# A fused GNN kernel: the edge pass selects four items in every six groups instead of four in twelve, and ScalarE makes half of the one-hots

## The chip, the cores and the metric

One core of one Trainium2 chip runs the whole program in one launch. The metric is the device time of one execution in microseconds; the median of several executions stands for a kernel.

## The reference

Four graph layers follow each other on 6250 nodes with 64 features and 206250 edges, which come sorted by destination. The change lies in the first layer, L0, which is below; L1 (two attention rounds), L2 and L3 (sums over edges with 16 and 32 relation types) come after it and gather rows in the same way.

```python
h = jnp.maximum(_layernorm(x, axis=-1), 0.0)
# L0, n nodes
incoming_norm = _segment_softmax(edge_weight, dst, n)
outgoing_norm = _segment_softmax(edge_weight, src, n)
norm = jnp.sqrt(incoming_norm * outgoing_norm)
x = x + jax.ops.segment_sum(norm[:, None] * h[src], dst, num_segments=n)
# then L1 (twice), L2 and L3 on the new x
```

So for every edge the row `h[src]` has to be fetched, multiplied by the edge's factor, and added to the row of `dst`.

## The kernel before, in words

**Tiling.** The edges are sorted into bins of destination nodes, and each bin is filled up to whole *items* of 128 edges (one edge per partition). Six items (`ITEMS`) are a *group*; there are 277 groups, in a ring of six slots (`RING`). There are 49 blocks of 128 nodes (`NB`).

**The edge pass** (`p_edge`) computes L0. All five engines walk through the 277 groups in the same order; each engine has its own list of steps per group, and semaphores tie them together. The program is unrolled, so the order is that of the code.

- GpSimd (POOL), `gather`: one indirect DMA per item fetches 128 rows of `tables[0]` from HBM into `rows`. It starts group g when the messages of group g-6 have been made (`msg_made`).
- VectorE (DVE), per group: `one_hots` of the next group (which edge belongs to which node of a block), `messages` (rows times factor, once the gathers have landed), `direct_sums` (adds the finished sums of the group two before into `acc`), and `pick` (below). Every sixth group, on average, a block of 128 nodes is finished in a few small steps, between which ScalarE (ACT) takes square roots.
- TensorE (PE), per group: `sums_per_node` opens a PSUM area with one matmul on zeros (`opened`) and runs the float32 matmuls that add the messages of each node; then `pick`.

**Picking.** The last item of some groups isn't gathered. Its 128 rows are *selected* on TensorE instead: the source table lies in SBUF as three bf16 parts (`pick_hm`, `pick_low`), block by block, and a one-hot matrix (which of the 128 nodes of block b is the source of which edge) times these parts, summed over all 49 blocks, gives the rows. A batch is four such items (`PICKED`) side by side, 512 columns:

- PE, `spread_nodes`: eight matmuls put the source numbers of the batch into PSUM (`p_nodes`), the same on all partitions.
- DVE, `pick`: for each block b, one comparison of `p_nodes` with `node_col[:, b]` (node number of this partition in block b) writes one one-hot of 128x512 into one of eight buffers (`pick_hots`, `HOTS`).
- PE, `pick`: per block, four pairs of matmuls (128 and 64 columns) on that one-hot; `pick_hot_used` counts the blocks done.
- ACT copies the finished parts from PSUM (`pick_parts`), DVE adds them up to `pick_rows`, and `messages` of the groups that have a picked item reads them.

A batch is spread over a window of `WINDOW` groups: before, twelve groups with four or five blocks each (`pick_cut`), and one picked item in every third group. Batch n is selected in window n and used in the next one. With 277 groups there are 21 batches, 84 picked items.

SyncE (SP) waits for the last `pick_hot_used` before it loads the first two pieces of `locals_` over the table parts; the next pass needs these pieces.

Of the kernel before, what the change touches and what calls it, by code (L numbers as in the profile page):

```python
# [25 lines left out]
WINDOW = 12  # L26
PICKED = 4
NORM_EPS = 1e-12
# [4 lines left out]
class Plan:  # L33


    def __init__(self, nodes, edges, rel_a, rel_b, bases):
        self.nodes, self.edges = nodes, edges
        self.rel_a, self.rel_b, self.bases = rel_a, rel_b, bases
        self.blocks = -(-nodes // P)
        self.last = nodes - (self.blocks - 1) * P  # L40
        self.lanes, self.cols = P, -(-edges // P)
        self.full, self.left = edges // self.cols, edges % self.cols
        self.stage = max(c for c in range(1, 27) if self.cols % (2 * c) == 0)
        self.stages = self.cols // (2 * self.stage)
# [12 lines left out]


        self.loops = (self.groups - RING) // RING - 1
        self.loops -= 2 + self.loops % 2  # L60
        first = RING * (self.loops + 1)
        for r in range(self.loops):
            assert self.whole_by(r) <= RING * (r + 1)
        self.rest, at = {}, 0
        for r in range(self.loops, self.blocks - 2):
            at = max(self.whole_by(r) - first, at, self.groups - first - 3 if r == self.blocks - 3 else 0)
            for k, later in enumerate((0, 1, 1, 2, 2, 2)):
                self.rest.setdefault(at + later, []).append((r, k))
            at += 3
        assert at <= self.groups - first  # L70
        self.ends_last = range(self.blocks - 2, self.blocks)

        self.stride = WINDOW // PICKED
        self.first_pick = WINDOW + self.stride
        self.batches = (self.groups - self.first_pick) // WINDOW
        self.picks = self.batches * PICKED
        assert self.first_pick + self.stride * self.picks <= self.groups

    def pick_of(self, g):

        k, off = divmod(g - self.first_pick, self.stride)
        return k if off == 0 and 0 <= k < self.picks else None
# [30 lines left out]
def gnn_program(nc, x, src, dst, type_a, type_b, weight, beta, w_a, basis, coeff, w_self, bias, out):  # L113
# [19 lines left out]
    with ctx:  # L133
# [160 lines left out]
        HOTS = 8  # L294
        flat_hots = hot_t.rearrange("p s j e -> p (s j e)")
# [3 lines left out]
        high_digit, low_digit = words[:, 256:256 + pl.picks], words[:, 384:384 + pl.picks]  # L299
        node_col = words[:, 512:512 + 2 * NB].bitcast(F32)  # L300
        ident_128 = words[:, 640:640 + P]
        assert 2 * pl.picks <= 256 and 2 * NB <= 128 and pl.picks <= 128
# [104 lines left out]
        pick_hot_made, pick_hot_used = sem("pick_hot_made"), sem("pick_hot_used")  # L407
# [338 lines left out]
        def _(act):  # L746
# [20 lines left out]
            def work(ps_):  # L767
# [95 lines left out]

                def pick(at):
                    batch, u, _ = pick_cut(at)
                    if u == 0 and 0 < batch <= pl.batches:
# [3 lines left out]
                        nc.scalar.copy(pick_parts, p_picked).then_inc(picks_kept, 1)  # L870

# [8 lines left out]
                if ps_.kind == EDGE:  # L880
                    steps.append((0, pick))
# [38 lines left out]
        def _(dve):  # L920
# [277 lines left out]
            def work(ps_):  # L1198
# [76 lines left out]
                def messages(at):  # L1275
# [4 lines left out]
                    else:  # L1280
# [6 lines left out]
                        if k is not None:  # L1287
                            v.tensor_tensor(to[:, 0:ITEMS - 1, 0:D], rows[:, at.slot, 0:ITEMS - 1, 0:D],
                                            factor[:, 0:ITEMS - 1].unsqueeze(2).to_broadcast([P, ITEMS - 1, D]), ALU.mult)
                            k = k % PICKED  # L1290
# [228 lines left out]
            v.tensor_scalar(node_col, iota[:, 0:NB], float(P), lane[:, 0:1], ALU.mult, ALU.add)  # L1519
            v.tensor_scalar(ident_128, iota[:, 0:P], lane[:, 0:1], float(P), ALU.is_equal, ALU.mult)  # L1520
# [3 lines left out]
            picked = pdi[:, pl.first_pick * ITEMS + ITEMS - 1::pl.stride * ITEMS, 0][:, 0:pl.picks]  # L1524
            link(v.tensor_scalar(digit_i, picked, 7, None, ALU.arith_shift_right))
            link(v.tensor_copy(high_digit, digit_i))
            link(v.tensor_scalar(digit_i, picked, 127, None, ALU.bitwise_and))
            v.tensor_copy(low_digit, digit_i).then_inc(digits_made, 1)
# [23 lines left out]
        def _(pe):  # L1552
# [92 lines left out]
            def work(ps_):  # L1645
# [111 lines left out]
                def pick(at):  # L1757
                    batch, u, cut = pick_cut(at)
                    for b in cut:
                        n = batch * NB + b  # L1760
                        pe.wait_ge(pick_hot_made, n + 1)
# [10 lines left out]
                    if u == WINDOW - 4 and batch + 1 < pl.batches:  # L1772
# [62 lines left out]
```

## Time and profile before

| | us |
|---|---|
| median of 3 runs | 12644.72 (12621.05 to 12648.49) |
| profiled execution, its own time | 12623.37 |
| its span, first to last instruction | 12621.1 |
| edge pass, first to last gather | 1976.6 (from 2180.3 to 4156.9) |
| granted TensorE clock, mean of the span | 0.524 |

The profile is of one execution. Spans are in microseconds from the first instruction. An engine's busy time leaves out its waits, and for GpSimd also the time between two DMA instructions, which appears as idle time released by "issue". The granted TensorE clock is given as a share of 2.4 GHz and has two levels here, 0.5 and 1; a stretch with a number between them saw both.

### The profile page before, as it was taken

The numbers are of one execution on the slowest core, as the hardware profiler recorded it, in microseconds if no ns is written. First come the engines' busy times: TensorE is split into PE (matmuls) and PEld (weight loads), VectorE is DVE, ScalarE is ACT, GpSimd is POOL, SyncE is SP. The second block draws the span as 40 slices with busy tenths as digits, with TensorE's granted clock in tenths as the row PEclk, the third lists the DMA queues.
The fourth block names the chain that finished last, engine by engine and source line by source line (L and its number), as shares of the span: only waits on it lengthen the run. The fifth ranks groups of instructions, "written<-read, shape, count | busy, mean of one in ns | idle before, by whom it ended". The sixth has DMA issues, their size and how long they took to land. (4 is left out here: it accounts for less than half of the span.)

```text
span 12621.1 us, 139938 instructions
## 1 busy us (share of the span) xinstructions
PE 7641.7 (61%) x43234; PEld 6487.3 (51%) x43308; DVE 6685.7 (53%) x14351; ACT 2518.4 (20%) x5840; POOL 9347.9 (74%) x9849
## 2 busy tenths in 40 slices
PE   8430000777776788888788888865555554444444
PEld 2230000666665677777788888863333343333333
DVE  6991000777776678888788888852222222222221
ACT  0000000000000455555455555530000000000000
POOL 5777777777777677777677777767777776777777
PEclk5555555666666555555555555555555555555555
DMA  1001000111111322222322222232222222111112
GB/s 37 5 6 20 5 5 24 33 28 28 28 28 36 45 55 55 55 55 55 49 62 66 66 66 66 65 48 50 51 50 50 50 52 43 27 27 27 27 27 26
DMA packets 427683, 504.42 MB, mean 40 GB/s; under 512 B 234528, under 2 KB 244384, under 8 KB 415040
## 3 DMA queue, kind: packets, MB, share of 16 engines
q0 software_dynamic: 314816, 276.83, 15.3%
q1 hardware_dynamic: 97874, 214.09, 5.0%
q8 instruction: 383, 6.28, 0.2%
q10 hardware_dynamic: 14316, 4.81, 0.2%
q14 instruction: 294, 2.41, 0.1%
HBM read 394.74 MB, written 94.54 MB: 39 GB/s over the span
## 5 line engine op out<-in xcount | busy, mean ns | idle before, releaser
L730 POOL DMA_INDIRECT Z<-table,pd x4902 | 4626.2, 944 | 1570.2 <-issue 1487.2
L1708 PE MATMUL ps<-Z 128*128 128x65 f32 x9972 | 2206.5, 404 | 2682.5 <-DMA Z<-table_b,pd 1198.3
L1708 PEld LDWEIGHTS ps<-Z 128*128 128x128 f32 x9972 | 2069.6, 313 | 2985.5 <-issue 2351.8
L1214 DVE TENSOR_TENSOR Z<-ps,pd 128x768 f32<-128x768 f32 x831 | 794.0, 956 | 2833.9 <-PE ps L1708 2822.4
L703 POOL DMA_INDIRECT bins_dst<-slot_d x1612 | 1581.7, 981 | 590.6 <-issue 488.7
L730 POOL DMA_INDIRECT Z<-table_a,pd x1662 | 1568.5, 944 | 554.0 <-issue 548.2
L730 POOL DMA_INDIRECT Z<-table_b,pd x1662 | 1568.1, 944 | 542.5 <-issue 508.0
L1691 PE MATMUL ps<-Z 128*128 128x65 f32 x6648 | 1525.7, 417 | 246.2 <-DVE Z L1294 237.3
L1657 PE MATMUL ps<-pay_d,hot 128*128 x6648 | 1555.5, 424 | 129.3 <-issue 104.9
L1691 PEld LDWEIGHTS ps<-Z 128*128 128x128 f32 x6648 | 1467.9, 331 | 315.9 <-issue 293.3
L1657 PEld LDWEIGHTS ps<-pay_d,hot 128*128 128x128 f32 x6648 | 1463.3, 330 | 243.9 <-issue 242.7
L1804 PE MATMUL ps<-ident,pd 128*128 128x128 f32 (+1 forms) x13 | 3.9, 441 | 1241.9 <-DMA pd<-bins_dst 1239.5
L1461 DVE TENSOR_SCALAR hot_t<-ps,hot_score 128x512 bf16<-128x512 f32 x1029 | 699.1, 742 | 0.0
L1769 PE MATMUL ps<-pay_d,hot_t 128*128 128x128 bf16 x4116 | 650.8, 281 | 8.3
L1804 PEld LDWEIGHTS ps<-ident,pd 128*128 128x128 f32 (+1 forms) x13 | 2.4, 225 | 1243.4 <-issue 1239.9
L1770 PE MATMUL ps<-pads,hot_t 128*128 128x64 bf16 x4116 | 635.5, 245 | 0.0
L1223 DVE TENSOR_TENSOR prod<-Z,ps 128x384 f32<-128x384 f32 x554 | 306.1, 552 | 561.7 <-DMA Z<-table,pd 545.9
L1769 PEld LDWEIGHTS ps<-pay_d,hot_t 128*128 128x128 bf16 x4116 | 576.5, 142 | 35.5 <-DVE hot_t L1461 19.2
L1515 DVE CAST pay_d<-Z 128x3136 bf16<-128x3136 f32 x1 | 3.4, 3419 | 1095.8 <-DMA slot_d<-pay_d 1095.8
L1211 DVE TENSOR_TENSOR Z<-ps,pd 128x768 f32<-128x768 f32 x554 | 527.6, 952 | 56.5 <-PE ps L1691 55.8
L1241 DVE TENSOR_TENSOR hot_score<-Z,ps 128x768 bf16<-128x768 f32 x554 | 528.4, 954 | 19.1
L1246 DVE TENSOR_REDUCE ps<-ps 128x6 f32<-128x768 f32 x554 | 531.0, 958 | 0.0
(310 smaller groups left out, 10354.5 us busy)
## 6 DMA issues: line engine op xcount, KB each, us to landing
pay_d<-locals_ SPq DMA_DIRECT2D x92, 1152.0 KB
Z<-table,pd POOLq DMA_INDIRECT x4902
table_b<-pay_d SPq DMA_DIRECT2D x192, 256.0 KB, 2.4
Z<-table_a,pd POOLq DMA_INDIRECT x1662
Z<-table_b,pd POOLq DMA_INDIRECT x1662
bins_dst<-slot_d POOLq DMA_INDIRECT x1612, 2.1
table_a<-kept SPq DMA_DIRECT2D x94, 256.0 KB
slot_d<-pay_d SPq DMA_DIRECT2D x62, 91.0 KB, 1.9
```

Of the source, the lines that this page charges most:

```text
L703: nc.gpsimd.indirect_dma_start(bins_dst, bass.IndirectOffsetOnAxis(ap=slot_d[0:LANES, s, c, FIELDS:FIELDS + 1], axis=0), slot_d[0:LANES, s ...
L730: nc.gpsimd.indirect_dma_start(rows[:, at.slot, j, 0:width], None, ps_.table, bass.IndirectOffsetOnAxis(ap=pdi[:, g * ITEMS + j, ps_.colum ...
L1211: v.tensor_tensor(hot_f[:, at.three, :, :], every, nodes, ALU.is_equal).then_inc(hot_f_made, 1)
L1214: v.tensor_tensor(hot_d[:, at.three, :, :], every, nodes, ALU.is_equal).then_inc(hot_f_made, 1)
L1241: v.tensor_tensor(hot_score[:, at.two, :, :], hot_f[:, at.three, :, :], lifted[:, at.two, :].unsqueeze(2).to_broadcast([P, ITEMS, P]), ALU ...
L1246: v.reduce_max(gmax[:, at.two, :].rearrange("p (a j) -> p a j", a=2), p_v[:, :, 0:HALF * P].rearrange("p a (j e) -> p a j e", j=HALF), AX) ...
L1461: v.tensor_scalar(pick_hots[n % HOTS], p_nodes[batch % 2], node_col[:, b:b + 1], None, ALU.is_equal).then_inc(pick_hot_made, 1)
L1657: last = mm(p_row[:, at.two, j, :], hot_32[:, at.two, j, :], of_block, start=True, stop=True)
L1691: last = mm(to[:, bass.ds(offset_of(at, j), ROW)], hot_f[:, at.three, j, :], msg[:, at.two, j, :], start=False, stop=at.g > 1 or j == ITEM ...
L1708: last = mm(p_pair[:, at.three, bass.ds(offset_of(at, j), ROW)], hot_d[:, at.three, j, :], given, start=False, stop=j == ITEMS - 1)
L1769: mm(to[:, 0:2 * D], of_edges, pick_hm[:, b, :], start=False, stop=False)
L1770: last = mm(to[:, 2 * D:3 * D], of_edges, pick_low[:, b, :], start=False, stop=b == NB - 1 and k % BANKED == BANKED - 1)
```

## The change

The window has six groups instead of twelve, with four picked items in it, in its groups 0, 1, 3 and 4 (`PICK_AT`). There are 44 batches and 176 picked items, the first in group 8. Each group now has eight blocks to select, in the last group of a window nine.

One-hots are shared out by their number n (49 per batch): those with even n are made by DVE as before, those with odd n by ACT. For this ACT copies `p_nodes` from PSUM into SBUF (`kept_nodes`, two buffers) once per batch; then each of its one-hots takes two steps, `Abs(number - node of this partition)` into `far` (two buffers) and `Relu(1 - far)` into the same ring of eight buffers. `pick_hot_made` becomes two semaphores, one for each maker, and TensorE waits on them in turn. DVE starts on a batch when ACT's copy of the numbers is made (`nodes_kept`). A small table `less_node` is made once ahead of the pass, and the list of picked sources is now cut out with four strides.

```diff
-WINDOW = 12
+WINDOW = 6
 PICKED = 4
+PICK_AT = (0, 1, 3, 4)
...
-        self.stride = WINDOW // PICKED
-        self.first_pick = WINDOW + self.stride
+        self.first_pick = WINDOW + 2
         self.batches = (self.groups - self.first_pick) // WINDOW
...
+        kept_nodes = [flat_32[:, k * WIDTH_P:(k + 1) * WIDTH_P] for k in range(2)]
+        far = [flat_32[:, k * WIDTH_P // 2:(k + 1) * WIDTH_P // 2].bitcast(BF16) for k in (4, 5)]
...
+                def keep_nodes(batch):
+
+                    act.wait_ge(nodes_spread, batch + 1)
+                    nc.scalar.copy(kept_nodes[batch % 2], p_nodes[batch % 2]).then_inc(nodes_kept, 1)
+
                 def pick(at):
-                    batch, u, _ = pick_cut(at)
+                    batch, u, cut = pick_cut(at)
...
                         nc.scalar.copy(pick_parts, p_picked).then_inc(picks_kept, 1)
+                    for b in cut:
+                        n = batch * NB + b
+                        if n % 2 == 0:
+                            continue
+                        if b < 2:
+                            act.wait_ge(nodes_kept, batch + 1)
+                        nc.scalar.activation(far[n // 2 % 2], kept_nodes[batch % 2], ACT.Abs, bias=less_node[:, b:b + 1]).then_inc(far_made, 1)
+                        act.wait_ge(far_made, n // 2 + 1)
+                        if n >= HOTS:
+                            act.wait_ge(pick_hot_used, n - HOTS + 1)
+                        nc.scalar.activation(pick_hots[n % HOTS], far[n // 2 % 2], ACT.Relu, bias=ones[:, 0:1],
+                                             scale=-1.0).then_inc(pick_hot_made[1], 1)
+                    if u == WINDOW - 1 and batch + 1 < pl.batches:
+                        keep_nodes(batch + 1)
...
+                            dve.wait_ge(picks_added, 2 * (k // PICKED + 1))
...
-                        if b == 0:
-                            dve.wait_ge(nodes_spread, batch + 1)
+                        if n % 2:
+                            continue
+                        if b < 2:
+                            dve.wait_ge(nodes_kept, batch + 1)
                         if n >= HOTS:
                             dve.wait_ge(pick_hot_used, n - HOTS + 1)
                         v.tensor_scalar(pick_hots[n % HOTS], p_nodes[batch % 2], node_col[:, b:b + 1], None,
-                                        ALU.is_equal).then_inc(pick_hot_made, 1)
+                                        ALU.is_equal).then_inc(pick_hot_made[0], 1)
...
-                    if batch > 1:
-                        pe.wait_ge(pick_hot_made, (batch - 1) * NB)
...
-                        pe.wait_ge(pick_hot_made, n + 1)
+                        pe.wait_ge(pick_hot_made[n % 2], n // 2 + 1)
...
-                    if u == WINDOW - 4 and batch + 1 < pl.batches:
+                    if u == WINDOW - 2 and batch + 1 < pl.batches:
                         spread_nodes(batch + 1)
```

On GpSimd, group 11 of the edge pass stood as follows before; `x2` marks two gathers in a row, so the group has six.

```order
L730 DMA Z<-table,pd 128x64 [waits msg_made]
L730 DMA Z<-table,pd 128x64
L730 DMA Z<-table,pd 128x64 [waits half_gathered4]
L730 DMA Z<-table,pd 128x64 x2
L730 DMA Z<-table,pd 128x64 [waits gathered4]
```

The same group 11 after the change has five.

```order
L733 DMA Z<-table,pd 128x64 [waits msg_made]
L733 DMA Z<-table,pd 128x64
L733 DMA Z<-table,pd 128x64 [waits half_gathered4]
L733 DMA Z<-table,pd 128x64
L733 DMA Z<-table,pd 128x64 [waits gathered4]
```

One gather is gone from this group; the waits stand where they stood. The same holds for 92 groups of the pass in all.

On ACT, the start of the edge pass before: the copy of a batch's parts (`kept<-ps`) stands between the square-root steps of the finished blocks (L812 to L843), and there is nothing else.

```order
L817 ACTIVATE Z<-Z 128x1 [waits blk_step1,bins_loaded_d,bins_begun]
L812 ACTIVATE Z<-Z 128x64 [waits blk_root,blk_step6]
L833 ACTIVATE Z<-Z,eps 128x1 [waits blk_root]
L812 ACTIVATE Z<-Z 128x64 [waits blk_root,blk_step9]
L843 ACTIVATE Z<-Z 128x1 [waits blk_root]
L870 COPY kept<-ps 128x768 [waits pick_hot_used]
```

After the change, at the border of the first and the second batch (`hot<-ps` is the copy of the numbers, L885 the `Abs`, L889 the `Relu`):

```order
L885 ACTIVATE hot<-hot,hot_score 128x512
L889 ACTIVATE hot_t<-hot,ones 128x512 [waits pick_hot_used,far_made]
L870 COPY hot<-ps 128x512 [waits nodes_spread]
L878 COPY kept<-ps 128x768 [waits pick_hot_used]
L885 ACTIVATE hot<-hot,hot_score 128x512 [waits nodes_kept]
```

Pairs of L885 and L889, 24 or 25 per batch, now fill the places between the copies and the square-root steps, and every L889 stands behind two waits.

## Rows read from the trace of the kernel before

**Rows 1.** The page: span, busy time of each engine, the chain that ended last.

```profile
span 12621.1 us, 139938 instructions
PE 7641.7 (61%) x43234; PEld 6487.3 (51%) x43308; DVE 6685.7 (53%) x14351; ACT 2518.4 (20%) x5840; POOL 9347.9 (74%) x9849
POOL 25%; issue 8%; DMA 0%; PE 0%; DVE 0%; ACT 0%; DVEq 0%; POOLq 0%; SPq 0%; ACTq 0%
```

**Rows 2.** Windows: length, busy PE, PEld, DVE, ACT, POOL, then clock, DMA.

```profile
2180.30:4156.90 1976.60, 1410.64 (x12034) 1248.60 (x12034) 1419.93 (x3188) 81.09 (x343) 1489.45 (x1578) 0.63 0.19 32
3000.00:3500.00 500.00, 373.28 (x3295) 330.41 (x3294) 379.19 (x844) 21.02 (x87) 378.08 (x401) 0.65 0.16 28
4500.00:5000.00 500.00, 433.95 (x2400) 397.54 (x2400) 401.60 (x943) 258.75 (x574) 376.60 (x400) 0.50 0.26 56
```

**Rows 3.** What GpSimd waited for from 2230 to 4120 us: total, times, longest.

```profile
POOL Z L730 <- issue: 461.4, 1514, 0.3
POOL Z L730 <- DVE Z L1294: 0.3, 1, 0.3
```

**Rows 4.** Groups by form, 2600 to 3900 us: count, busy us, mean ns, idle before.

```profile
L730 POOL DMA_INDIRECT Z<-table,pd x1042 | 983.6, 944 | 317.6 <-issue 317.6
...
L870 ACT COPY kept<-ps 128x768 f32<-128x768 f32 x16 | 12.8, 798 | 139.1 <-PE ps L1770 139.1
...
L1467 DVE TENSOR_TENSOR kept<-kept 128x256 f32<-128x256 f32 x15 | 6.4, 426 | 0.5
```

**Rows 5.** Waits of DVE and PE in the same stretch.

```profile
DVE Z L1284 <- DMA Z<-table,pd: 290.2, 167, 3.6
PE ps L1708 <- DVE Z L1294: 257.4, 122, 3.2
```

**Rows 6.** Timeline of PE, two groups: start, us, instruction, count, idle before.

```profile
2212.70 1.55 PE L1708 MATMUL ps<-Z 128*128 128x65 f32 x12
2214.09 0.22 PE L1769 MATMUL ps<-pay_d,hot_t 128*128 128x128 bf16 x1
...
2215.55 0.33 PE L1678 MATMUL ps<-zeros_b 1*128 1x390 bf16 x1
2215.81 0.44 PE L1708 MATMUL ps<-Z 128*128 128x65 f32 x2
...
3117.83 2.82 PE L1708 MATMUL ps<-Z 128*128 128x65 f32 x12 [3.08 <-DVE Z L1294]
3120.44 0.31 PE L1769 MATMUL ps<-pay_d,hot_t 128*128 128x128 bf16 x1
...
3122.86 0.29 PE L1769 MATMUL ps<-pay_d,hot_t 128*128 128x128 bf16 x1
```

**Rows 7.** Windows around these groups, columns as in rows 2.

```profile
2217.00:2222.00 5.00, 4.72 (x73) 4.15 (x71) 5.00 (x11) 0.00 (x0) 3.78 (x5) 1.00 0.34 67
3104.00:3110.00 6.00, 5.90 (x51) 5.90 (x52) 4.71 (x11) 0.20 (x1) 4.47 (x6) 0.50 0.14 26
3110.50:3114.50 4.00, 3.39 (x46) 2.92 (x45) 3.86 (x10) 0.00 (x0) 2.90 (x4) 1.00 0.14 25
3118.00:3123.00 5.00, 5.00 (x44) 4.99 (x44) 4.36 (x9) 0.55 (x3) 3.78 (x5) 0.50 0.15 26
```

**Rows 8.** Timeline of ACT in the attention pass.

```profile
4407.32 0.92 ACT L782 ACTIVATE hot<-Z,ones 128x768 f32<-128x768 bf16 x1
4408.14 0.47 ACT L804 COPY ps<-zeros 128x390 f32<-128x390 f32 x1
4408.56 0.93 ACT L772 ACTIVATE Z<-pay_d,less_lane 128x768 bf16<-128x768 bf16 x1
4409.52 0.94 ACT L777 ACTIVATE hot_t<-Z,ones 128x768 bf16<-128x768 bf16 x1
```

**Rows 9.** Groups by form after 8300 us: a copy of 512 columns.

```profile
L858 ACT COPY pay_d<-ps 128x512 f32<-128x512 f32 x192 | 112.3, 585 | 1282.6 <-PE ps L1726 1123.1 <-remote 159.1
```

**Rows 10.** Timeline of SP's queue: the load of the first two pieces.

```profile
4018.93 0.85 SPq L628 DMA_DIRECT2D pay_d<-locals_  x2
```

More of the change, by code:

```diff
@@ L71, in __init__ @@
         self.ends_last = range(self.blocks - 2, self.blocks)
-        self.stride = WINDOW // PICKED
-        self.first_pick = WINDOW + self.stride
+        self.first_pick = WINDOW + 2
         self.batches = (self.groups - self.first_pick) // WINDOW
         self.picks = self.batches * PICKED
-        assert self.first_pick + self.stride * self.picks <= self.groups
     def pick_of(self, g):
-        k, off = divmod(g - self.first_pick, self.stride)
-        return k if off == 0 and 0 <= k < self.picks else None
+        batch, off = divmod(g - self.first_pick, WINDOW)
+        return batch * PICKED + PICK_AT.index(off) if off in PICK_AT and 0 <= batch < self.batches else None
     def whole_by(self, r):
@@ L294, in gnn_program @@
         HOTS = 8
+        flat_32 = hot_32.rearrange("p s j n -> p (s j n)")
+        kept_nodes = [flat_32[:, k * WIDTH_P:(k + 1) * WIDTH_P] for k in range(2)]
+        far = [flat_32[:, k * WIDTH_P // 2:(k + 1) * WIDTH_P // 2].bitcast(BF16) for k in (4, 5)]
         flat_hots = hot_t.rearrange("p s j e -> p (s j e)")
@@ L298, in gnn_program @@
         digit_i = words[:, 0:2 * pl.picks].bitcast(I32)
[L299 to L302, printed above, removed]
+        high_digit, low_digit = words[:, 384:384 + pl.picks], words[:, 576:576 + pl.picks]
+        node_col, less_node = (words[:, k:k + 2 * NB].bitcast(F32) for k in (768, 896))
+        ident_128 = words[:, 1024:1024 + P]
+        assert pl.picks <= 192 and 2 * NB <= 128
         pick_parts = kept[:, 0:PICKED * 3 * D].rearrange("p (k j q) -> p k j q", k=2, q=3 * D)
@@ L406, in gnn_program @@
         digits_made, nodes_spread = sem("digits_made"), sem("nodes_spread")
-        pick_hot_made, pick_hot_used = sem("pick_hot_made"), sem("pick_hot_used")
+        pick_hot_made, pick_hot_used = (sem("pick_hot_made_v"), sem("pick_hot_made_s")), sem("pick_hot_used")
+        far_made, nodes_kept = sem("far_made"), sem("nodes_kept")
         picks_kept, picks_added = sem("picks_kept"), sem("picks_added")
@@ L880, in work @@
                 if ps_.kind == EDGE:
+                    act.wait_ge(local_stored, LOCAL_STORES)
+                    keep_nodes(0)
                     steps.append((0, pick))
@@ L1519, in _ @@
             v.tensor_scalar(node_col, iota[:, 0:NB], float(P), lane[:, 0:1], ALU.mult, ALU.add)
+            v.tensor_scalar(less_node, iota[:, 0:NB], -float(P), lane[:, 0:1], ALU.mult, ALU.subtract)
             v.tensor_scalar(ident_128, iota[:, 0:P], lane[:, 0:1], float(P), ALU.is_equal, ALU.mult)
@@ L1523, in _ @@
             dve.wait_ge(bins_loaded_d, 16)
[L1524 to L1528, printed above, removed]
+            first = pl.first_pick * ITEMS + ITEMS - 1
+            picked = pdi[:, first:first + pl.batches * WINDOW * ITEMS, 0].rearrange(
+                "p (m h r s) -> p m h r s", h=2, r=WINDOW // 2, s=ITEMS)[:, :, :, 0:2, 0]
+            digits = [d.rearrange("p (m h r) -> p m h r", h=2, r=2) for d in (digit_i, high_digit, low_digit)]
+            link(v.tensor_scalar(digits[0], picked, 7, None, ALU.arith_shift_right))
+            link(v.tensor_copy(digits[1], digits[0]))
+            link(v.tensor_scalar(digits[0], picked, 127, None, ALU.bitwise_and))
+            v.tensor_copy(digits[2], digits[0]).then_inc(digits_made, 1)
             for b in range(LOCAL_TURNS):
```

## The prediction

> **What bounds the kernel now.** The page comes first [rows 1]. GpSimd is the busiest engine, and the chain that ended last is made of GpSimd's gathers (25%) and the time between them ("issue", 8%) and of next to nothing else. So a gather saved should be worth its whole period, if nothing else takes GpSimd's place. That question belongs to the edge pass alone, so I cut the view by stage [rows 2]: from the first to the last gather, 1976.6 us, GpSimd issues 1578 gathers (277 groups of six, less 84 picked items). In the steady middle, PE is busy 75%, DVE 76%, ACT 4%, and the clock granted to TensorE is 0.65 on the mean. GpSimd's waits say whether its idle share is slack or its own pace [rows 3]: 461.4 us in 1514 pieces of at most 0.3 us, "issue", and 0.3 us once for DVE. It never waits for the others. One gather takes (983.6 + 317.6) / 1042 = 1.249 us [rows 4]. The others wait for it: DVE 290.2 us for gathers to land, PE 257.4 us for DVE's messages, in 1300 us [rows 5].
>
> The natural unit is six groups, one window of the new kernel. Before, GpSimd needs 34 gathers for it on the mean, 34 x 1.249 = 42.46 us. Afterwards 32, or 39.96 us. Whether the change pays is the question whether PE, DVE and ACT each fit their new work into 39.96 us.
>
> **What is removed.** 176 - 84 = 92 gathers: 92 x 1.249 = **-114.9 us**, in full if GpSimd still waits for nothing.
>
> **DVE.** It makes every second one-hot, but twice as many are needed, so it makes as many per group as before. What it has now is 379.19 us of 500 [rows 2], 32.2 us per 42.46. To it come two more sums of picked parts per twelve groups, at 0.43 us each, so 0.43 per six (L1467) [rows 4], and two more messages in two pieces, the second piece a quarter of such a sum's columns, so at most 0.43 us for both. That makes 33.1 us, 83% of 39.96. No term on the path, as long as DVE waits for landings today.
>
> **ACT.** This is the new load, and no row shows a one-hot of 512 columns on ACT. The nearest are the 768-column steps of the attention pass, which are the same two functions, the second waiting for the first [rows 8]: from `Abs` to `Relu` 0.96 us (4408.56 to 4409.52), from a `Relu` to the next instruction, which waits for nothing, 0.82 us (4407.32 to 4408.14). Two copies give the price of a column: (798 - 585) / 256 = 0.83 ns [rows 4, 9], so 256 fewer columns save 0.21 us. A pair then costs 0.75 + 0.61 = 1.36 us. Per six groups there are 24.5 pairs, 33.3 us. To them come what ACT does today, 21.02 us of 500 or 1.8 us [rows 2], half a copy of parts more (0.4) and one copy of the numbers (0.585): 36.1 us, 90% of 39.96. It fits, but ACT becomes the engine with the least room. The bounds: no cheaper than two copies of 512 columns, 1.17 us, and no dearer than the 768-column pair as it stands, 1.78 us. With 2.8 us besides the pairs, ACT sets the pace above (39.96 - 2.8) / 24.5 = 1.52 us per pair, and the gain is used up at (42.46 - 2.8) / 24.5 = 1.62 us. At 1.78 us a window takes 46.4 us, and 44 windows cost (46.4 - 42.46) x 44 = +173 us. I take 1.36, since the rows are of the same functions, and half of their width is not in doubt.
>
> ACT also has waits. Its square-root steps wait for DVE within the same group, its copy of parts waits for PE's last block of a batch, and queued behind them stand its own one-hots, for which PE waits. A single wait of this kind is covered by GpSimd's lead: messages may run up to six groups late before a gather is held back, some 40 us. Only a mean above 39.96 us counts, and 10% of it is left for these waits.
>
> **PE.** Its block work doubles per group. Two groups of the timeline give the price at either clock [rows 6, 7]. With the clock full, one group with four blocks takes 3.11 us (2212.70 to 2215.81), of which the four blocks take 1.46 us, 0.365 each, and the rest 1.65. With the clock at half, the float32 matmuls take 2.61 us, 16 pairs start within 2.42 us (15 steps), 0.645 us per block, and with twice the 0.26 us of the opening the rest is 3.13. A window has 49 blocks, and by its columns the spreading and clearing of a batch is worth 2.3 blocks more. So a window is 6 x 1.65 + 51.3 x 0.365 = **28.6 us** at full clock and 6 x 3.13 + 51.3 x 0.645 = **51.9 us** at half. It fits into 39.96 us at one level and not at the other. This is the real question of the change.
>
> The profile speaks for the full clock. At the pass's start, when rows were waiting and PE had no gap, the clock was full (2217 to 2222 us: busy 4.72 of 5 us, granted 1.00); it was full from 3110.5 to 3114.5, after PE had been busy 5.90 of 6 us; and it was at half again from 3118, after PE had stood idle for 3.08 us waiting for messages [rows 6, 7]. So in this pass half clock goes with the idle time that each group leaves. After the change, at half clock, PE would have 51.9 us of work for 40 us, so no gaps at all, which is the state that brought the full clock. That corrects itself: PE falls behind, has no gaps, gets the full clock, catches up. On the mean PE keeps pace if the full clock is granted in at least 37% of the time (a share h at half clock leaves 39.96 x (1 - 0.449 h) of full-clock time, and 28.6 are needed). That is a mean of 0.68, against 0.65 now with a quarter of the time idle. I expect 0.75 to 0.9. How quickly it turns back and forth does not matter, again because of GpSimd's lead.
>
> **Moved waits.** The last selected block comes in group 263 instead of 251, and SP loads `locals_` behind it. That load was issued at 4018.9 us [rows 10], in group 260, because SP first has the rows of 42 blocks to store; now it goes out some four groups later, still about 90 us ahead of the pass's last gather. Nothing. The start of the pass has a little more to make (a table, longer lists of digits, the first copy): about 1 us on DVE, while GpSimd already gathers. Nothing.
>
> **The sum.** 12623.4 - 114.9 = 12508.5 us on the scale of the profiled execution. That execution lies 21.3 us below the median of the runs shown, so for a median I give 12644.7 - 114.9, **12530 us**. About 25 us, 0.2%, is what a measurement of this kernel can tell from no change.
>
> **The rivals.**
> - *ACT sets the pace.* Each `Relu` stands behind two waits, and the borders of the batches put two copies into ACT's queue. With 1.57 us per pair, waits counted in, a window takes 41.3 us, half of the gain goes: about 12585 on the median's scale. At 1.62 us there is no change, 12645. For it: 90% filled is near the edge. Against it: the rows of the same pair and the lead of six groups. Chance 0.14, of which 0.09 are still faster by over 0.2%, 0.05 about the same.
> - *PE stays at half clock*, and the kernel gets slower. In the attention pass PE is busy 87% and the clock is at 0.50 all the time [rows 2], so being busy alone doesn't raise it; the float32 matmuls in each group could hold it down here too. Then 44 windows cost (51.9 - 42.46) x 44 = +415 us, 13060 on the median's scale. The point from which PE decides is the mean clock of 0.68. Against it: the rows of this pass, which have the same float32 matmuls between the blocks, and got the full clock. Chance 0.06.
> - *ACT is much dearer than the rows say* (1.7 us and above): slower by 0 to 173 us. Chance 0.04.
> - *The matmuls' own spacing stays as it is at half clock*, whatever the clock: 0.645 / 8 = 81 ns, because something else than the array, the loading of the weights, sets it. Then a batch's 410 matmuls take 33.1 us, a window 43.0 us, and 44 windows would cost (43.0 - 42.46) x 44 = +24 us, 12670. It decides from (39.96 - 9.9) / 410 = 73 ns. Against it [rows 6]: at full clock the 32 matmuls of four blocks took 1.46 us, 46 ns each. Chance 0.02. The Trainium skill has a rule to this effect (TensorE: Matmul & The Clock Gate, section "Back-to-back issue gap"): a stream of pairs of a weight load and a matmul of 128 columns settles at about 81 ns per matmul at full clock. By that rule alone this rival would win; the trace of this kernel, where half of the matmuls have 64 columns, disagrees with it, and the trace decides.
>
> **How the numbers follow.** GpSimd keeps the pace: 0.74, at 12505 to 12535, with the profiled scale as the lower end. The range goes up to the partly used gain, to 12600, and leaves out what is above, about 0.17. Faster 0.83, the same 0.05, slower 0.12.
>
> **What would show it.** GpSimd's waits in the pass are "issue" alone, with 1486 gathers and a pass of about 1862 us; the granted clock in its middle is above 0.68; ACT is busy 85 to 95%, a pair takes 1.3 to 1.45 us from `Abs` to `Abs`; DVE still waits for landings; the attention passes are as before. The prediction is wrong if GpSimd waits for `msg_made`: then PE's waits tell which engine is late, ACT's one-hots (pair above 1.52 us) or PE itself (clock near 0.5, no idle time).

## The result, and the profile after

| | us |
|---|---|
| before, median of 4 runs | 12644.65 (12621.05 to 12648.49) |
| after, median of 4 runs | 12532.15 (12531.39 to 12533.81) |
| ratio after to before | 0.9911, 95% interval 0.9899 to 0.9923 |
| profiled execution after, its own time | 12532.9 |

The kernel is 112.5 us faster by the medians; 12530 was predicted. Lines of the changed kernel carry new numbers: the gather is now L733, messages L1312 to L1319, float32 matmuls L1739, selection matmuls L1798 and L1799, VectorE's one-hot L1488, ScalarE's L885 and L889, its copies L870 and L878.

The page of the kernel after: span, busy time of each engine, and the chain of work that ended last.

```profile
span 12531.1 us, 161893 instructions
PE 7740.9 (62%) x52480; PEld 6615.7 (53%) x52554; DVE 6733.7 (54%) x14539; ACT 3994.5 (32%) x8063; POOL 9291.9 (74%) x9757
POOL 68%; issue 23%; DVE 3%; PE 3%; DMA 1%; DVEq 0%; ACT 0%; SPq 0%; POOLq 0%; ACTq 0%
```

GpSimd has 9757 instructions instead of 9849 [rows 1], the 92 gathers. The chain, which here covers 91% of the span, is GpSimd's and the time between its instructions. By windows (the edge pass from first to last gather, its middle, and a piece of the attention pass; columns as in [rows 2]):

```profile
2184.84:4052.50 1867.66, 1505.40 (x21279) 1376.51 (x21280) 1478.10 (x3375) 1557.02 (x2566) 1409.38 (x1486) 0.86 0.17 33
3000.00:3500.00 500.00, 416.80 (x5969) 382.50 (x5965) 407.35 (x927) 441.02 (x723) 378.38 (x399) 0.87 0.14 29
4500.00:5000.00 500.00, 438.16 (x2403) 398.61 (x2403) 400.38 (x945) 260.33 (x575) 378.00 (x401) 0.50 0.23 54
```

The pass has shrunk by 108.9 us, from 1976.6 us [rows 2] to 1867.7, with 1486 gathers. ScalarE went from 4% to 88% in its middle, TensorE from 75% to 83%, and the granted clock from 0.65 to 0.87. The attention pass is unchanged: 0.50 at 88% busy. GpSimd's waits from 2230 to 4050 us (total, times, longest) remain its own pace, but for 2.8 us:

```profile
POOL Z L733 <- issue: 441.6, 1448, 0.3
POOL Z L733 <- DMA Z<-table,pd: 2.5, 2, 1.5
POOL Z L733 <- DVE Z L1319: 0.3, 1, 0.3
```

The groups by form from 2600 to 3900 us (count, busy us, mean ns, idle before), which answer to [rows 4]:

```profile
L733 POOL DMA_INDIRECT Z<-table,pd x1038 | 984.6, 949 | 316.6 <-issue 316.6
...
L889 ACT ACTIVATE hot_t<-hot,ones 128x512 bf16<-128x512 bf16 x793 | 572.3, 722 | 28.0 <-PE ps L1799 2.1
L885 ACT ACTIVATE hot<-hot,hot_score 128x512 bf16<-128x512 f32 x793 | 560.5, 707 | 0.0
L1488 DVE TENSOR_SCALAR hot_t<-ps,hot_score 128x512 bf16<-128x512 f32 x792 | 538.3, 742 | 0.7 <-PE ps L1799 0.7
L878 ACT COPY kept<-ps 128x768 f32<-128x768 f32 x33 | 26.4, 799 | 35.5 <-PE ps L1799 34.3
L870 ACT COPY hot<-ps 128x512 f32<-128x512 f32 x33 | 18.7, 566 | 0.0
```

A gather takes (984.6 + 316.6) / 1038 = 1.2536 us here, so a window of six groups takes 32 x 1.2536 = 40.1 us. The waits of the engines in the same stretch, beside [rows 5]; the first line stands alone because it is of the kernel before, a further row of TensorE's waits for messages that [rows 5] leaves out:

```profile
PE ps L1708 <- DVE Z L1291: 50.0, 52, 1.9
```

```profile
DVE Z L1308 <- DMA Z<-table,pd: 212.6, 169, 3.5
PE ps L1739 <- DVE Z L1316: 106.3, 82, 3.0
PE ps L1739 <- DVE Z L1319: 78.5, 46, 3.9
ACT kept L878 <- PE ps L1799: 34.3, 24, 4.6
PE ps L1798 <- ACT hot_t L889: 21.7, 51, 0.5
```

VectorE still waits for gathers to land, and TensorE's matmuls for VectorE's messages: 106.3 + 78.5 = 184.8 us, against 257.4 + 50.0 = 307.4 before. For ScalarE's one-hots they wait 21.7 us in 1300 us, never more than 0.5 us. The timeline of ScalarE (start, us) shows the pair that no row of before had: from L885 to L885 1.37 us (3004.87 to 3006.24), of which 0.74 us to the `Relu`.

```profile
3004.87 0.71 ACT L885 ACTIVATE hot<-hot,hot_score 128x512 bf16<-128x512 f32 x1
3005.61 0.72 ACT L889 ACTIVATE hot_t<-hot,ones 128x512 bf16<-128x512 bf16 x1
3006.24 0.70 ACT L885 ACTIVATE hot<-hot,hot_score 128x512 bf16<-128x512 f32 x1
```

And the clock, in windows of 5 us (columns as in [rows 2]; PE is the first busy time, the clock stands behind the last):

```profile
3000.00:3005.00 5.00, 3.61 (x59) 3.09 (x55) 4.26 (x14) 4.77 (x9) 3.78 (x5) 0.93 0.18 36
3005.00:3010.00 5.00, 5.00 (x43) 4.26 (x44) 3.15 (x6) 4.87 (x8) 3.78 (x5) 0.50 0.12 27
3010.00:3015.00 5.00, 5.00 (x80) 4.75 (x78) 4.47 (x9) 4.90 (x8) 3.78 (x5) 0.89 0.14 29
3015.00:3020.00 5.00, 4.01 (x69) 3.69 (x67) 4.06 (x10) 4.87 (x8) 3.78 (x5) 1.00 0.11 23
```

TensorE had gaps up to 3005, then worked at half clock without any gap, got the full clock for most of the next 5 us, started nearly twice the matmuls there (80 for 43, not all of the same kind), and had gaps again.

### The profile page after: what moved, and what is told of

Its sections match the earlier page's. It is cut to its first block, busy times and chain, and to the rows that moved or that the text cites. A ratio compares the mean times of both kernels' runs of the same rounds, so it can differ in the third digit from the quotient of the medians.

```text
span 12531.1 us, 161893 instructions
## 1 busy us (share of the span) xinstructions
PE 7740.9 (62%) x52480; PEld 6615.7 (53%) x52554; DVE 6733.7 (54%) x14539; ACT 3994.5 (32%) x8063; POOL 9291.9 (74%) x9757
## 4 chain that ended last, share of the span: by engine, by line
POOL 68%; issue 23%; DVE 3%; PE 3%; DMA 1%; DVEq 0%; ACT 0%; SPq 0%; POOLq 0%; ACTq 0%
POOL Z L733 60%; POOL bins_dst L706 8%; DVE pd L1192 2%; PE ps L1643 1%; PE ps L1641 1%; DMA Z<-table,pd 1%; DVE ps L1187 1%; PE ps L1642 1%; PE ps L1722 0%; PE ps L1757 0%; DMA Z<-table_a,pd 0%; PE ps L1599 0%; DMA bins_dst<-slot_d 0%; PE ps L1688 0%; DMA Z<-table_b,pd 0%
## 5 line engine op out<-in xcount | busy, mean ns | idle before, releaser
L733 POOL DMA_INDIRECT Z<-table,pd x4810 | 4554.7, 947 | 1537.7 <-issue 1461.5
L1739 PE MATMUL ps<-Z 128*128 128x65 f32 x9972 | 2040.0, 381 | 2448.5 <-DMA Z<-table_b,pd 1201.7
L1739 PEld LDWEIGHTS ps<-Z 128*128 128x128 f32 x9972 | 1910.0, 291 | 2721.7 <-issue 2368.4
L1238 DVE TENSOR_TENSOR Z<-ps,pd 128x768 f32<-128x768 f32 x831 | 794.3, 956 | 2847.8 <-PE ps L1739 2836.1
L733 POOL DMA_INDIRECT Z<-table_a,pd x1662 | 1572.8, 946 | 552.9 <-issue 548.9
L733 POOL DMA_INDIRECT Z<-table_b,pd x1662 | 1572.6, 946 | 543.4 <-issue 505.7
L1722 PE MATMUL ps<-Z 128*128 128x65 f32 x6648 | 1525.3, 417 | 249.9 <-DVE Z L1319 240.1
L1722 PEld LDWEIGHTS ps<-Z 128*128 128x128 f32 x6648 | 1467.4, 331 | 318.9 <-issue 297.7
L1798 PE MATMUL ps<-pay_d,hot_t 128*128 128x128 bf16 x8624 | 926.0, 236 | 37.2 <-ACT hot_t L889 35.1
L1799 PE MATMUL ps<-pads,hot_t 128*128 128x64 bf16 x8624 | 911.9, 207 | 0.0
L1798 PEld LDWEIGHTS ps<-pay_d,hot_t 128*128 128x128 bf16 x8624 | 873.4, 111 | 70.2 <-ACT hot_t L889 52.4
L1799 PEld LDWEIGHTS ps<-pads,hot_t 128*128 128x128 bf16 x8624 | 825.1, 105 | 0.0
L889 ACT ACTIVATE hot_t<-hot,ones 128x512 bf16<-128x512 bf16 x1078 | 778.0, 722 | 39.1 <-PE ps L1799 3.9
L885 ACT ACTIVATE hot<-hot,hot_score 128x512 bf16<-128x512 f32 x1078 | 762.0, 707 | 0.0
L1488 DVE TENSOR_SCALAR hot_t<-ps,hot_score 128x512 bf16<-128x512 f32 x1078 | 733.2, 742 | 5.9 <-PE ps L1799 5.2
L790 ACT ACTIVATE ps<-shifted,lift 128x6 f32<-128x6 f32 x554 | 148.8, 269 | 1722.2 <-DVE shifted L1297 1722.2
```

The costliest lines, as they stand in the source:

```text
L733: nc.gpsimd.indirect_dma_start(rows[:, at.slot, j, 0:width], None, ps_.table, bass.IndirectOffsetOnAxis(ap=pdi[:, g * ITEMS + j, ps_.colum ...
L885: nc.scalar.activation(far[n // 2 % 2], kept_nodes[batch % 2], ACT.Abs, bias=less_node[:, b:b + 1]).then_inc(far_made, 1)
L889: nc.scalar.activation(pick_hots[n % HOTS], far[n // 2 % 2], ACT.Relu, bias=ones[:, 0:1], scale=-1.0).then_inc(pick_hot_made[1], 1)
L1238: v.tensor_tensor(hot_d[:, at.three, :, :], every, nodes, ALU.is_equal).then_inc(hot_f_made, 1)
L1722: last = mm(to[:, bass.ds(offset_of(at, j), ROW)], hot_f[:, at.three, j, :], msg[:, at.two, j, :], start=False, stop=at.g > 1 or j == ITEM ...
L1739: last = mm(p_pair[:, at.three, bass.ds(offset_of(at, j), ROW)], hot_d[:, at.three, j, :], given, start=False, stop=j == ITEMS - 1)
```

## The experiments

The runs come from three chips, each with the kernel before beside them. On the first (all items gathered, all one-hots on VectorE, `Abs` in halves, matmuls doubled) the kernel before took 12621.99 us in one run. On the second (the changed kernel itself, `Abs` in three pieces, and the two kernels with a lead of three) it took 12627.27 in one run, on the third (closer windows, reading the copy) 12619.48, the median of 11 runs from 12614.4 to 12624.23. The changed kernel ran on the second chip, 115.1 us below. For the other two its time is an estimate: 12621.99 - 115.1 = **12507** and 12619.48 - 115.1 = **12504** us. The kernels of the first two chips ran once each, so where some 20 us matter, the text goes by the length of the edge pass in the trace, from the start of its first gather to the end of its last. That is 1862.9 us in the changed kernel on the second chip.

**The changed kernel again.** The profiled execution of after is only 12623.4 - 12532.9 = 90.5 us below that of before, 24 less than the 92 gathers are worth.

> The changed kernel itself, on the chip of the three runs beside it, as their base. The execution profiled after the change had GpSimd's indirect DMAs some 2.5 ns longer each than the one before, in all passes, also those the change leaves alone; 9757 of them make 24 us. If that belongs to the execution and not to the change, then beside a run of the kernel before near 12622 us this one is near 12509 us (12623.4 - 114.9). If the change itself makes GpSimd's instructions longer, it stays 90 us below the kernel before, near 12531 us.

12512.16 us beside 12627.27, a difference of **115.1 us**. The groups by form over the whole span, first of the profiled execution after, then of this run, show what differed:

```profile
L706 POOL DMA_INDIRECT bins_dst<-slot_d x1612 | 1588.5, 985 | 588.4 <-issue 488.7 <-DMA slot_d<-pay_d 86.1 <-DMA bins_dst<-slot_d 13.3
...
L733 POOL DMA_INDIRECT Z<-table_b,pd x1662 | 1572.6, 946 | 543.4 <-issue 505.7 <-DMA table_b<-Z 34.1 <-DMA Z<-table_b,pd 3.7
```

```profile
L706 POOL DMA_INDIRECT bins_dst<-slot_d x1612 | 1582.2, 982 | 588.9 <-issue 489.7 <-DMA slot_d<-pay_d 85.8 <-DMA bins_dst<-slot_d 12.8
...
L733 POOL DMA_INDIRECT Z<-table_b,pd x1662 | 1568.2, 944 | 544.8 <-issue 505.0 <-DMA table_b<-Z 34.8 <-DMA Z<-table_b,pd 4.7
```

The same instruction of the same kernel, in passes that the change leaves alone, takes 2 to 3 ns more in one execution than in the other; over 9757 instructions that is about the missing 24 us. It belongs to the execution, or to the chip that it ran on, and not to the change.

**All items gathered.** Does the gain come from the gathers or from the clock?

```diff
-gathers = ITEMS - (ps_.kind == EDGE and pl.pick_of(g) is not None)
+gathers = ITEMS
...
-return (self.gathers(at) + 1) * (16 * THREE) - 16 * picked
+return (self.gathers(at) + 1) * (16 * THREE)
```

> The changed kernel, but GpSimd gathers all six items of every group; the selection on VectorE, ScalarE and TensorE is done and used as before, the 176 gathered items more are not used. If GpSimd's gathers set the pace of the edge pass: 1662 gathers instead of 1486, 176 x 1.2536 us = +221 us, about 12753 us. The rival says that the gain has another source, the higher clock of TensorE with more selection work (0.86 instead of 0.63 to 0.65): then the gathers are worth nothing and the time stays near 12532 us.

12731.14 us, 224 above the changed kernel, 1.27 us for each of the 176 gathers; the edge pass is 218.8 us longer, 1.24 us for each. The granted clock in the middle of the pass was still 0.83. All the selection work and nearly all of the higher clock were there, and the gain was gone: it is the gathers.

**All one-hots on VectorE.** VectorE takes every n, ScalarE none, and TensorE waits for the one maker.

```diff
-if n % 2 == 0:        # ScalarE
+if n >= 0:
     continue
...
-if n % 2:             # VectorE
-    continue
...
-pe.wait_ge(pick_hot_made[n % 2], n // 2 + 1)
+pe.wait_ge(pick_hot_made[0], n + 1)
```

> The changed kernel, but VectorE makes all 49 one-hots of a window and ScalarE none. If each engine must fit into GpSimd's window of 40.1 us: VectorE is busy 407.35 of 500 us now, 32.6 us per window, and 24.5 one-hots more at 0.68 to 0.74 us make 49.3 to 50.8 us. 44 windows cost +405 to +470 us, 12940 to 13000 us, and GpSimd waits for messages. The rival: ScalarE's share wasn't needed, since VectorE overlaps its own work better than the sum says: 12532 us.

12857.3 us, 350 above the changed kernel: below the expected 405 to 470. The middle of the pass by windows, and GpSimd's waits from 2600 to 3900 us:

```profile
3000.00:3500.00 500.00, 406.25 (x4955) 349.88 (x4952) 494.30 (x1025) 29.34 (x97) 311.62 (x331) 0.83 0.13 24
```

```profile
POOL Z L733 <- issue: 213.3, 699, 0.3
POOL Z L733 <- DVE Z L1316: 169.1, 108, 3.2
POOL Z L733 <- DVE Z L1319: 107.5, 53, 3.0
```

VectorE is busy 99%, and GpSimd waits for its messages. With 331 gathers in 500 us a window takes 32 x 500 / 331 = 48.3 us. 44 windows would cost (48.3 - 39.96) x 44 = 367 us; 350 were measured, and the edge pass is 343.5 us longer. The expected window of 49.3 to 50.8 us was too long; which term of that sum was too high stays open. Why the cost lies below 367 us comes out of the next runs.

**ScalarE dearer, in two doses.** Each `Abs` is made in pieces, so what an instruction costs besides its columns is paid again.

```diff
-nc.scalar.activation(far[...], kept_nodes[batch % 2], ACT.Abs, bias=...).then_inc(far_made, 1)
-act.wait_ge(far_made, n // 2 + 1)
+cuts = (0, 256, WIDTH_P)        # three pieces: (0, 128, 256, WIDTH_P)
+for lo, hi in zip(cuts, cuts[1:]):
+    nc.scalar.activation(far[...][:, lo:hi], kept_nodes[batch % 2][:, lo:hi], ACT.Abs, bias=...).then_inc(far_made, 1)
+act.wait_ge(far_made, 2 * (n // 2 + 1))        # three pieces: 3 * (...)
```

> The changed kernel, but each Abs of ScalarE is made in two halves of 256 columns, so that a pair costs once more what does not hang on the columns, about 0.2 us: 1.57 us instead of 1.37. If ScalarE sets the pace above 1.52 us per pair, as the prediction worked out, a window takes 24.5 x 1.57 + 2.8 = 41.3 us instead of 40.1, and 44 windows cost +50 us: 12585 us, with GpSimd waiting for messages. Rival 1: ScalarE's waits (copies, square roots) already fill its idle tenth, so the whole 24.5 x 0.2 = 4.9 us per window come on top: 12745 us. Rival 2: ScalarE has more room than counted: 12532 us.

In halves: 12520.28 us, only 13 above the changed kernel, and the edge pass is 1872.3 us, 9.4 longer. The dose was what was meant: in ScalarE's timeline a pair takes 1.55 us (3006.21 to 3007.76), and ScalarE is busy 97%.

```profile
3006.21 0.89 ACT L887 ACTIVATE hot<-hot,hot_score 128x256 bf16<-128x256 f32 x2
3007.13 0.72 ACT L891 ACTIVATE hot_t<-hot,ones 128x512 bf16<-128x512 bf16 x1
3007.76 0.89 ACT L887 ACTIVATE hot<-hot,hot_score 128x256 bf16<-128x256 f32 x2
```

So ScalarE's window is 24.5 x 1.55 + 2.8 = 40.8 us, which is also the mean distance from one batch's last `Relu` to the next one's in this trace. It is 0.8 longer than GpSimd's 39.96, and 44 of them should cost 36 us. GpSimd's waits for messages from 2150 to 4400 us come to 12 us.

```profile
POOL Z L733 <- DVE Z L1318: 6.1, 8, 2.3
POOL Z L733 <- DVE Z L1321: 6.0, 9, 3.4
```

That led to the theory that GpSimd's lead (it may be six groups ahead of the messages) takes up a steady lateness too, once, up to some length. The larger dose:

> The changed kernel, each Abs of ScalarE made in three pieces (128, 128 and 256 columns). In halves a pair took 1.55 us, 0.18 more than whole, so now about 1.73 us, and ScalarE's window is 24.5 x 1.73 + 2.8 = 45.2 us against GpSimd's 39.96. By the prediction's rule (44 windows at the difference): +230 us, about 12740 us beside a changed kernel of 12509. The theory that the lead of six groups is used up once, and only then the difference is paid, takes 40 us off: about 12700 us. Rival: ScalarE's real room is larger, 12650 us or less.

12719.41 us, 207 above the changed kernel. A pair takes 1.74 us (its timeline has `Abs` at 3002.48 and 3004.22), ScalarE's window by the sum 45.4 us; by the prediction's rule (45.4 - 39.96) x 44 = 239 us. Again some 30 us less than the rule, as the theory has it, though not the 40 us that were expected of it.

**The lead itself.** If the lead pays for those 20 to 30 us, a shorter one must not. The edit, once in the changed kernel and once in the one with `Abs` in halves:

```diff
-pool.wait_ge(used, done(g + (...) - RING))
+pool.wait_ge(used, done(g + (...) - (3 if ps_.kind == EDGE else RING)))
```

> The changed kernel, with GpSimd allowed three groups ahead of the messages in the edge pass instead of six. The longest single waits of ScalarE and TensorE in the pass are below 5 us, and three groups are 20 us: if only the mean of each engine's work counts, the time is that of the changed kernel. Rival: the waits of the engines pile up at the borders of the batches, and the lead of six was needed to hide them: 5 us and more per window, 100 to 200 us slower.

> Each Abs in two halves (a pair of 1.55 us, ScalarE's window 40.8 us against 39.96, 0.8 us late per window, 36 us over the pass), and in the edge pass GpSimd may be only three groups ahead of the messages instead of six. With six groups this cost 11 us. If GpSimd's lead swallows lateness once, up to its length, half of it, 20 us, is missing here: about 30 us over the changed kernel, 12540 us beside 12509. Rival: the lead swallows nothing of a steady lateness and ScalarE merely had more room than counted: as with six groups, 12520 us.

Alone, the lead of three costs nothing: 12510.28 us against 12512.16. With `Abs` in halves it is 12546.15 us, **34 above** the changed kernel where the lead of six left 13. The edge pass is 1891.7 us, 28.8 longer than the changed kernel's, where it was 9.4 with the lead of six: the shorter lead costs 19 us, the length of three groups. GpSimd's waits from 2230 to 4120 us with lead three:

```profile
POOL Z L733 <- DVE Z L1318: 25.5, 19, 2.9
...
POOL Z L733 <- DVE Z L1321: 9.6, 16, 3.4
```

So of the steady lateness of 36 us six groups of lead take up some 27 and three groups some 7. The traces show how, group by group: the time from the end of a group's last gather to the end of its last message, by which the messages trail. In means of twelve groups, between the start and the end of the pass, it stays at 2.3 to 2.8 us in the changed kernel. With `Abs` in halves and the lead of six it grows steadily from 5 to 33 us, and GpSimd first waits more than 1 us for messages at group 240. With the lead of three it stops growing at about 12 us, and such waits begin at group 81. With three pieces and the lead of six it stops at about 38 us, and they begin at group 43. A lead of n groups thus lets the messages trail by about n - 1 groups: two of 6.8 us (40.7 / 6) are 14 us, five of 7.5 us (45.2 / 6) are 38. Up to there GpSimd waits for next to nothing. What the lead took up is not paid at the pass's end either, since the last selected block comes in group 263 of 277 and the others then catch up: with `Abs` in halves and the lead of six the messages trail by 36.6 us at group 263 and by 5.5 at group 272.

**TensorE's selection work doubled.** Every selection matmul runs twice, so the selected rows come out doubled and the result is not that of the reference.

```diff
 mm(to[:, 0:2 * D], of_edges, pick_hm[:, b, :], start=False, stop=False)
+mm(to[:, 2 * D:3 * D], of_edges, pick_low[:, b, :], start=False, stop=False)
+mm(to[:, 0:2 * D], of_edges, pick_hm[:, b, :], start=False, stop=False)
 last = mm(to[:, 2 * D:3 * D], of_edges, pick_low[:, b, :], ...)
```

> The changed kernel, but every selection matmul on TensorE is done twice (the selected rows come out doubled, so this part of the sums is changed). If more work without gaps brings the full clock, as the prediction says, a window takes 28.6 + 49 x 0.365 = 46.5 us of TensorE, 44 windows cost (46.5 - 40.1) x 44 = +280 us, 12815 us, and the granted clock in the pass is near 1.0. The rival says that the float32 matmuls of each group hold the clock at half whenever there is enough of them: 51.9 + 49 x 0.645 = 83.5 us per window, +1910 us, about 14440 us, clock near 0.5; anything between gives the share of both.

12726.77 us, 220 above the changed kernel, and the granted clock is 1.00 through the middle of the pass, with PE busy 99%:

```profile
3000.00:3500.00 500.00, 497.42 (x9661) 475.83 (x9659) 369.20 (x827) 390.16 (x644) 335.80 (x355) 1.00 0.15 27
```

With 355 gathers in 500 us a window takes 45.1 us; 46.5 was expected from the full-clock price of [rows 6], 83.5 at half clock. Almost without gaps, the float32 matmuls of each group did not bring the clock down in this pass.

**Closer windows, and where VectorE reads.** Three kernels on the third chip. The first selects four items in every five groups, 53 batches and 212 picked items, and gives ScalarE four one-hots of nine; the second only lets VectorE read ScalarE's copy of the numbers; the third does both.

```diff
-WINDOW = 6
+WINDOW = 5
-PICK_AT = (0, 1, 3, 4)
+PICK_AT = (0, 1, 2, 3)
...
+BY_ACT = (1, 3, 5, 7)
...
+def act_makes(n):
+
+    return n % 9 in BY_ACT
...
-if n % 2 == 0:
+if not act_makes(n):
     continue
```

```diff
-v.tensor_scalar(pick_hots[n % HOTS], p_nodes[batch % 2], node_col[:, b:b + 1], None,
+v.tensor_scalar(pick_hots[n % HOTS], kept_nodes[batch % 2], node_col[:, b:b + 1], None,
```

> Four picked items in every five groups (53 batches, 212 picked items, 36 gathers fewer), ScalarE making four of nine one-hots instead of one of two. GpSimd's window is 26 x 1.249 = 32.5 us. VectorE: 407.35 of 500 us busy make 32.6 us per six groups, of which 24.5 x 0.742 = 18.2 are one-hots and 0.86 sums of parts; per five groups 12.2, and 27.2 one-hots at 0.68 to 0.74: 30.7 to 32.4 us. ScalarE: 21.8 x 1.37 + 2.9 = 32.8 us, 0.3 late per window, 16 us over the pass, which the lead of six groups covers. TensorE 5 x 1.65 + 51.3 x 0.365 = 27 us at full clock. If means and the lead are all that count: 45 us below the changed kernel, about 12467 us beside 12512. Rival: two engines filled to 95 to 101% that wait for each other can't keep the pace, a window takes 34.5 us or more, and the time is that of the changed kernel or up to 50 us above it.

Five groups: **12467.69 us** (12465.68 to 12470.28), ratio to before 0.988 [0.9863, 0.9896], 36.7 us below the changed kernel's 12504, where 45 were expected for 36 gathers. That the time itself is the expected 12467 is luck, since that was reckoned from 12512, the changed kernel's time on another chip. The edge pass is 1820.9 us, 42.0 shorter than the changed kernel's, and its gathers are 2.5 ns longer on the mean (946.9 against 944.4), 3.6 us in all. By windows, and GpSimd's longest row of waits from 2200 to 4120 us:

```profile
3000.00:3500.00 500.00, 445.05 (x7148) 397.94 (x7145) 479.23 (x1074) 479.21 (x789) 378.42 (x400) 0.97 0.16 29
```

```profile
POOL Z L745 <- issue: 457.7, 1502, 0.3
```

VectorE and ScalarE are both 96% busy, and in the pass GpSimd still waits for next to nothing but itself.

> The changed kernel, but VectorE's comparisons read the numbers from ScalarE's copy in SBUF instead of PSUM. From PSUM one takes 0.742 us, 0.68 from start to start; from SBUF somewhere between 0.28 and 0.68 (a bf16 row of 1612 columns takes 0.577 us). Theory: VectorE was not the bound, so the time stays within 0.1%, with VectorE less busy. Rival: VectorE gets faster and GpSimd slower. The Trainium skill (SBUF - State Buffer, section SBUF: two separate sides) says that a fast mode of VectorE on SBUF operands takes a port that GpSimd needs to write its DMA descriptors, and that one of them then waits for the whole instruction of the other. By that, 24.5 comparisons of some 0.4 us per window could hold up GpSimd by up to 10 us per window, at most 430 us in the pass, and a gather's mean of 944 ns would be longer in the edge pass alone.

Reading the copy: 12586.84 us, ratio to before 0.9973 [0.9963, 0.9984], some **82 us slower** than the changed kernel, although VectorE's one-hot fell from 742 to 484 ns. The groups by form from 2600 to 3900 us, in the edge pass:

```profile
L1488 DVE TENSOR_SCALAR hot_t<-hot,hot_score 128x512 bf16<-128x512 f32 x763 | 323.7, 484 | 9.8 <-PE ps L1799 9.8
...
L733 POOL DMA_INDIRECT Z<-table,pd x995 | 997.4, 1002 | 303.2 <-issue 303.2
```

and from 4500 to 5600 us, in the attention pass, where no such comparison runs:

```profile
L733 POOL DMA_INDIRECT Z<-table,pd x882 | 832.6, 944 | 268.8 <-issue 268.4 <-DMA Z<-table,pd 0.3
```

A gather takes 1002 ns in the pass and 944 elsewhere; 58 ns x 1486 = 86 us, the whole loss. GpSimd waits for nobody; its own instruction is longer, and not every one is. Of the pass's 1486 gathers 494 overlap a comparison of VectorE in time; they take 1102 ns on the mean, the other 992 take 948, so 78 of the 82 us beyond 944 ns lie in the overlapping ones. In the changed kernel, where the comparison reads PSUM, 797 gathers overlap one and take 944 ns. An example, four comparisons of VectorE (up to 3014.61 us) and two gathers, the first beside them, the second after:

```profile
3012.78 1.83 DVE L1488 TENSOR_SCALAR hot_t<-hot,hot_score 128x512 bf16<-128x512 f32 x4
```

```profile
3013.89 1.15 POOL L733 DMA_INDIRECT Z<-table,pd  x1 [0.30 <-issue]
3015.35 0.94 POOL L733 DMA_INDIRECT Z<-table,pd  x1 [0.30 <-issue]
```

> Both: four picked items in every five groups, ScalarE makes four of nine one-hots, and VectorE's comparisons read ScalarE's copy in SBUF. If reading from SBUF costs nobody anything, VectorE has room (27.2 one-hots at 0.45 us and 12.2 make 24.4 us of 32.5) and only ScalarE is full: 12467 us beside a changed kernel of 12512. Rival: GpSimd is held up by VectorE's fast comparisons, and the time lies above that of the kernel with five groups that reads PSUM, by as much per one-hot as reading from SBUF costs with six groups.

Both: 12561.75 us, ratio 0.9954 [0.9938, 0.9971], 94 us above the five groups that read PSUM. The same view has the gather at 1017 ns, 73 above 944; 73 ns x 1450 gathers = 106 us, about the loss. Here 625 gathers overlap a comparison and take 1095 ns on the mean, the others 951.

## Why the prediction was right, and where its steps missed

- *GpSimd bounds the pass.* Right, but the first line given for it doesn't show it: the chain of the page before [rows 1] covers only the last third of the span, from 8371.75 us on, and holds nothing of the edge pass. What shows it are GpSimd's waits there [rows 3] and the all-gathered kernel.
- *What is removed, -114.9 us in full.* Right: 115.1 us in the two runs side by side, 112.5 by the medians, and the all-gathered kernel gives it back.
- *The sum, 12508.5 us on the scale of the profiled execution, 12530 for a median.* The median is 12532.15, and that it is so near is in part luck. The execution profiled after lies 24 us above 12508.5, since its GpSimd instructions were 2 to 3 ns longer in all passes; a run with 944 ns per gather came to 12512.16. The size of a gather moved between executions, not the count. The runs before that lie near 12645 may have had the longer instructions too, which would explain why the medians agree; no trace of them shows it.
- *VectorE, 33.1 us per window.* 407.35 of 500 us are 32.7 us per 40.1. Right, and it kept waiting for landings (212.6 us).
- *ScalarE, 1.36 us per pair, 36.1 us per window.* 1.37 us, and 441.02 of 500 us are 35.4 per window. Taking the attention pass's pair from 768 to 512 columns by the price of a column was good to 1%; it is a third of the width that went, not the half that the prediction names.
- *ScalarE would set the pace above 1.52 us per pair, half of the gain would be gone at 1.57, all at 1.62.* The turning point stands, the prices behind it were too high: 1.55 us cost 9 to 13 us, not 36, and 1.74 us cost 207, not 239. The step that failed is "only a mean above 39.96 us counts": in a pass of finite length the lead of six groups also took up some 27 to 32 us of a steady lateness, and the run with a lead of three gives 19 of them back. By an estimate from these runs the whole gain of 115 us would be used up at about (39.96 + (115 + 27) / 44 - 2.8) / 24.5 = 1.65 us.
- *A single wait is covered by the lead.* Right with room to spare: half of the lead gave the same time. The border waits (ScalarE's copy of parts, 4.6 us at most) never reached GpSimd. The lead itself is somewhat shorter than the six groups and 40 us of the prediction, since the messages could trail by five groups at most.
- *TensorE keeps pace above a mean clock of 0.68, expected 0.75 to 0.9.* 0.87 in the middle of the pass, in the alternation that was argued (the windows of 5 us show it), and 1.00 when the selection was doubled. The rival of half clock (13060 us) and that of a fixed 81 ns per matmul fell: the doubled kernel's window leaves (45.1 - 6 x 1.65) = 35.2 us for 100.3 blocks' worth of eight matmuls, 44 ns each. The Trainium skill's figure of about 81 ns for matmuls of 128 columns (TensorE: Matmul & The Clock Gate, section "Back-to-back issue gap") does not hold for these pairs of 128 and 64 columns; the measurement decides.
- *Moved waits, nothing.* The load of `locals_` went out at 3966.1 us, 86 us ahead of the end of the pass's last gather (some 90 had been predicted). By the gathers begun it went out in group 258 before, not 260, and in group 265 after, seven groups later and not four. The line's instructions on SyncE's queue, with first and last start:

```profile
L631 SPq DMA_DIRECT2D pay_d<-locals_ x4: 343/424/437, 3966.1 to 6181.7; - x4
```

What stays open: why the float32 work of the attention pass keeps TensorE at half clock at 88% busy, while the edge pass with the same kind of matmuls gets the full clock.

## What to carry to other kernels

When one engine sets the pace by the number of its instructions, cost the new load of every other engine per unit of that pace, at both clock levels for TensorE; what fits, however tightly (96% on two engines here), cost next to nothing. A lead of several groups hides single waits and, in a pass that ends with lighter work, part of a steady lateness as well, once, so a small overrun costs less than its rate times the length. And before making an engine faster, look at what its operands share with the engine that sets the pace.

## What the hardware showed that was not expected

VectorE's comparison on float32 operands in SBUF is faster than from PSUM (484 against 742 ns), and GpSimd's indirect DMAs in the same pass become 58 to 73 ns longer on the mean (1002 and 1017 against 944). The Trainium skill describes this (SBUF — State Buffer, section "SBUF: two separate sides"): VectorE in a two-port mode locks out GpSimd, which then can't write its descriptors. The two runs agree with the effect, and the longer gathers are those that overlap a comparison from SBUF (1102 against 948 ns); that it is the port, no run separates from another cause. In this kernel it is worth 82 us to leave VectorE on the slower source.
